# Attention and channel mix on one core: probabilities transposed by DMAs and VectorE, x's squares by way of DRAM, a new turn order on TensorE

## The chip, the cores and the metric

The kernel runs on one core of a Trainium2 chip. The metric is the device time of one execution in microseconds. Engines by name: TensorE (PE) multiplies matrices, VectorE (DVE), ScalarE (ACT) and GpSimd (POOL) do elementwise work, SyncE (SP) issues most DMAs. Each has a queue of its own that runs in order, and they wait for each other by semaphores.

## The reference

x has 16 items of 512 rows and 256 features. Each item is computed alone:

```
xn = (x - mean) / sqrt(var + 1e-5)                       # over the 256 features
k, q, v = xn @ Wk.T + bk,  xn @ Wq.T + bq,  xn @ Wv.T + bv
p = softmax(causal(q @ k.T / 16));   attn = p @ v        # 512 x 512, lower triangle
x_prev = xn shifted down by one row (zeros first)
xr = mu_r * xn + (1 - mu_r) * x_prev;   xk likewise with mu_k
mix = sigmoid(xr @ Wr.T) * (relu(xk @ Wkf.T) ** 2 @ Wvf.T)
out = x + attn + mix
```

## The kernel before

The kernel is written straight for the five engines, each with its queue and its semaphores by hand. Line numbers are those of the kernel before.

**Precision.** A product of two fp32 tensors is made of three passes in fp32r (three_passes, L219 to L224): every operand is split into a high part (_hi, rounded, written by ScalarE) and a low part (_lo, the rest, a subtraction on VectorE or GpSimd). So each intermediate tensor costs one pass on ScalarE and one on VectorE or GpSimd before TensorE can use it.

**One item on TensorE (L387 to L399),** for b in 0 to 15: scores(b) (t against x, four row tiles, the longest first), transpose_x(b+1) for b + 1 < 2 alone, keys(b) (512 columns, two groups), transpose_probs(b) (ten 128x128 blocks of the lower triangle), gates(b), project_t(b+1), project_v(b+1), channel_mix(b), attention(b). t holds x times the product of Wq and Wk, so scores are one product. Ahead of the loop stand six warm-up products on zeros, the transposes of the weights, and t and v of item 0.

**Around it.** maxima (VectorE) adds the mask and takes row maxima from PSUM, exps (ScalarE) writes probs with row sums, transpose_probs puts the blocks through TensorE to PSUM, and pT_hi (ScalarE, L511) and pT_lo (VectorE, L661) split them for attention. weigh (L640) scales attention's result by 1/sum and adds x, on VectorE, as its last step of an iteration. GpSimd squares relu (act, L751), makes act_lo (L755), the low parts of the two mixes (L721), and adds the gated mix to x_all (L766). Then SP stores the item.

**x transposed.** From item 2 on xn doesn't go through TensorE. move_squares (L190) issues 16 DMAs that move 32-row blocks of xn to other partitions of SBUF, and one VectorE transpose in 32x32 squares (L550) finishes the job into xT in SBUF. From xT come x_hi (L430), x_lo (L562), diff = x less its predecessor (L558), and the mixes, mu times diff plus predecessor (L570), all in SBUF.

**PSUM.** There are eight banks of 512 columns. The bank tables at L35 to L49 say which step uses which; every step waits for the reader of its bank's last content, and much of the order above is set by that.

**SP's queue (L205 to L215)** per item: load of item b + 4, 16 DMAs for x's squares of b + 2 once xn is there, the store of item b once GpSimd has added.

Of the kernel before, what the change touches and what calls it, by code (L numbers as in the profile page):

```python
# [4 lines left out]
def attention_and_channel_mix_kernel(nc, x, Wk, bk, Wq, bq, Wv, bv, Wr, Wkf, Wvf, mu_r, mu_k, out):  # L5
# [10 lines left out]
    EPS = 1e-5  # L16
    UNIT = float(D) ** -0.5
    MASKED = -1e30
    WARM_UP = 6
# [15 lines left out]
    SCORES = {3: (3, 0), 2: (4, 0), 1: (2, 0), 0: (2, 256)}  # L35
    SCORE_ORDER = (3, 2, 1, 0)

    XT_BANK = (3, 4)
    BY_SQUARES = 2
    KEY_BANK = (5, 6)  # L40
    PROB_BANK = (7, 0, 1)
    GATE_BANK = (2, 5)
    T_BANK = (3, 4)
    V_BANK = (6, 2)
    FFN_BANK = (5, 7)
    ATTN_BANK = (0, 1)
    ATTN_ORDER = (3, 2, 1, 0)

    LAST_ATTN_BANK = {3: 1, 2: 0, 1: 3, 0: 4}  # L49

    ctx = ExitStack()
    with ctx:  # L52
# [8 lines left out]
        x_all = sb("x_all", [P, B, NT, D])  # L61
        xn = sb("xn", [P, NT, D])
        xT = sb("xT", [P, NC, S + 2])

        squares = sb("squares", [P, S // SQ, PAIR])
        x_hi, x_lo = sb("x_hi", [P, NC, S], F32R), sb("x_lo", [P, NC, S], F32R)
        x_first, t_first = sb("x_first", [P, NC, P]), sb("t_first", [P, NC, P])
        diff = sb("diff", [P, NC, S])
# [11 lines left out]
        gate = sb("gate", [P, NT, D])  # L80
# [5 lines left out]
        neg_max, row_sum, inv_sum = sb("neg_max", [P, NT]), sb("row_sum", [P, NT]), sb("inv_sum", [P, NT])  # L86
# [4 lines left out]
        raw = {n: sb(f"raw_{n}", [P, NC, D]) for n in ("q", "k", "v", "kf", "r", "vf")}  # L91
        QKV = {"q": 0, "k": 1, "v": 2}
        bias, shift = sb("bias", [P, 3, NC]), sb("shift", [P, 3, NC])
# [3 lines left out]
        scratch = {"q": gate[:, 0:2, :], "k": gate[:, 2:4, :], "v": relu[:, 0, :].rearrange("p (c o) -> p c o", o=D)}  # L97
# [3 lines left out]

        psum = ctx.enter_context(nc.psum_tensor("psum", [P, 8, 512], F32))
# [13 lines left out]

        def features(ap):

            return ap.rearrange("p (q c) -> p c q", c=NC)
# [6 lines left out]
        y_stored = sem("y_stored")  # L126
        w_loaded = {n: sem(f"w_loaded_{n}") for n in ("q", "k", "v", "kf", "r", "vf")}
        b_loaded = {n: sem(f"b_loaded_{n}") for n in ("q", "k", "v")}
        mu_loaded = sem("mu_loaded")
# [6 lines left out]
        xT_copied, x_hi_ready, x_lo_ready = sem("xT_copied"), sem("x_hi_ready"), sem("x_lo_ready")  # L136
        x_first_ready = sem("x_first_ready")
        diff_ready = sem("diff_ready")
# [19 lines left out]
        w_whole_ready, mix_w_lo_ready = sem("w_whole_ready"), sem("mix_w_lo_ready")  # L158

        W_BANK = {"kf": 0, "m": 5, "v": 2, "r": 1, "vf": 7}  # L160
        W_AT = {n: i + 1 for i, n in enumerate(W_BANK)}
        ATTN_W_AT = {"m": 1, "v": 2}
        MIX_W_AT = {"kf": 1, "r": 2, "vf": 3}
        W_SCALE = {"m": 1.0, "v": 1.0, "kf": 1.0, "r": 1.0, "vf": 0.5}
# [10 lines left out]
        def _(sp):  # L175
# [11 lines left out]
            def load(b):  # L187
                sp.dma_start(x_all[:, b, :, :], x_v[b]).then_inc(x_loaded[b], 16)

            def move_squares(b):  # L190
# [3 lines left out]
                to = squares[:, :, :].rearrange("p (t a) e -> p a t e", a=NB)  # L194
                for a in range(NB):
                    for g in range(NB):
                        sp.dma_start(to[g * SQ:(g + 1) * SQ, a],
                                     xn[a * SQ:(a + 1) * SQ, :, g * PAIR:(g + 1) * PAIR]).then_inc(squares_moved, 16)
# [6 lines left out]
            for b in range(B - 1):  # L205
                if b + 4 < B:
                    load(b + 4)
                if b + 2 < B:
                    move_squares(b + 2)
                sp.wait_ge(y_ready, 2 * b + 2)  # L210
                sp.dma_start(out_v[b], x_all[:, b, :, :]).then_inc(y_stored, 16)
            for n, i in enumerate(ATTN_ORDER):
                sp.wait_ge(attn_added, 4 * (B - 1) + n + 1)
                sp.dma_start(out_v[B - 1, :, i, :], x_all[:, B - 1, i, :]).then_inc(y_stored, 16)
            sp.wait_ge(y_stored, 16 * (B - 1 + NT))  # L215

        @block.tensor
        def _(pe):
# [10 lines left out]
            def transpose_x(b):  # L229
                pe.wait_ge(xn_ready, 4 * b + 4)  # L230
                if b > 0:

                    pe.wait_ge(exp_ready, 4 * b - 2)
                for c in range(NC):
# [3 lines left out]
                    last.then_inc(xT_ready, 1)  # L238

            def project_t(b):  # L240
                pe.wait_ge(x_lo_ready, 2 * b + 2)
                if b == 0:
                    pe.wait_ge(xT_copied, NC)
                else:

                    pe.wait_ge(exp_ready, 4 * b - 2)
                    if b < BY_SQUARES:
                        pe.wait_ge(x_hi_ready, 2 * b + 2)
                        pe.wait_ge(xT_copied, 2 * b + 2)
# [5 lines left out]
            def project_v(b):  # L255
                if b > 0:

                    pe.wait_ge(relu_ready, 2 * b)
                for i in range(NT):
                    if i == 2 and b > 0:  # L260
                        pe.wait_ge(tanh_ready, 2 * b - 1)
# [13 lines left out]

            pe.wait_ge(zeroed, 1)
            for _ in range(WARM_UP):
                nc.tensor.matmul(psum[:, 7, 0:2 * P], probs[:, 0:P], probs[:, 0:2 * P], start=True, stop=True)
            pe.wait_ge(consts_ready, 4)
            pe.wait_ge(w_loaded["kf"], 16)  # L280
            transpose_w("kf")
            pe.wait_ge(w_shifted["q"], 2)
# [507 lines left out]
```

## Time and profile before

| | us |
|---|---|
| median of 3 runs | 387.54 (386.21 to 388.44) |
| the profiled execution, its own time | 387.87 |
| its span, first to last instruction | 386.1 |
| TensorE busy | 374.4 |
| VectorE busy | 328.4 |
| ScalarE busy | 236.5 |
| GpSimd busy | 242.5 |
| granted TensorE clock, mean over the span | 0.987 |

The profiled execution's time is its span and 1.8 us around it. Busy times are sums over the whole span; each engine's queue is in order, so an engine that is busy for less than the span has waited somewhere, which says nothing yet about who sets the end. In the views below a row has its start in us from the start of the span, its length in us, the engine, the line, the operation, the tiles, the count of instructions merged into it, and in brackets the idle time before it and what ended that.

### The profile page before, as it was taken

Reading aid. Unit: us, or ns where it says so; the run is one execution under the profiler, and the core shown is the slowest. Engines: PE = TensorE matmul, PEld = TensorE weight load, DVE = VectorE, ACT = ScalarE, POOL = GpSimd, SP = SyncE. Lnnn points to the kernel's source line nnn. Section 1 sums busy time; section 2 is a strip of 40 time slices with the busy share of each in tenths; the row PEclk is TensorE's granted clock in tenths of the full one; section 3 lists DMA queues with packets and bytes.
Section 4 is the critical chain, followed back from the end, with each engine's and each line's share of the span. In section 5 each row is a group of like instructions: output and inputs, shape, how many; then the busy total and the mean of one; then the engine's idle time right before and its main releaser. Section 6 shows DMA issues by size and latency. Waiting matters only on the chain.

```text
span 386.1 us, 7170 instructions
## 1 busy us (share of the span) xinstructions
PE 374.4 (97%) x2580; PEld 348.3 (90%) x2580; DVE 328.4 (85%) x639; ACT 236.5 (61%) x521; POOL 242.5 (63%) x179
## 2 busy tenths in 40 slices
PE   6888999999999999999999999999999999999986
PEld 4778999989999998999999899999989999999986
DVE  2897969989798988979798898979889897978744
ACT  4488739394683939467393947749293774928370
POOL 6357556765657686565668656566865656676650
PEclk9698999999999999999999999999999999999999
DMA  7600131232412213231321323132132112130011
GB/s 217 200 20 1 36 104 37 45 110 48 117 31 80 71 41 111 48 117 34 83 65 39 110 49 115 36 89 61 37 115 49 58 35 75 22 81 11 0 56 54
DMA packets 51043, 26.16 MB, mean 68 GB/s; under 512 B 33088, under 2 KB 51008, under 8 KB 51008
## 3 DMA queue, kind: packets, MB, share of 16 engines
q1 hardware_dynamic: 50304, 25.18, 24.0%
q10 hardware_dynamic: 544, 0.52, 0.4%
q8 instruction: 20, 0.33, 0.4%
q0 software_dynamic: 160, 0.01, 0.2%
q14 instruction: 15, 0.12, 0.1%
HBM read 9.97 MB, written 8.39 MB: 48 GB/s over the span
## 4 chain that ended last, share of the span: by engine, by line
PE 92%; ACT 3%; DMA 2%; DVE 1%; POOLq 1%; POOL 0%; issue 0%; DVEq 0%
PE psum L221 28%; PE psum L223 28%; PE psum L222 28%; PE psum L345 4%; PE psum L313 2%; DMA bias<-in_L_attn_bk 2%; PE psum L286 1%; PE psum L236 1%; POOLq L52 1%; ACT xn L441 1%; ACT pT_hi L511 0%; ACT probs L491 0%; ACT mixr_hi L448 0%; ACT v_hi L459 0%; POOL bias L690 0%
## 5 line engine op out<-in xcount | busy, mean ns | idle before, releaser
L491 ACT ACTIVATE probs<-psum,neg_max 128x512 f32<-128x512 f32 (+1 forms) x64 | 33.5, 530 | 108.3 <-DVE neg_max L635 108.3
L751 POOL TENSOR_TENSOR act<-relu 128x512 f32<-128x512 f32 x32 | 51.7, 1634 | 59.2 <-ACT relu L498 59.2
L715 POOL TENSOR_TENSOR rstd<-var_eps,neg_half 128x4 f32<-128x4 f32 x16 | 16.3, 1020 | 54.0 <-DVE var_eps L545 54.0
L755 POOL TENSOR_TENSOR act_lo<-act,act_hi 128x512 fp32r<-128x512 f32 x32 | 47.5, 1508 | 1.1 <-ACT act_hi L514 1.1
L570 DVE SCALAR_TENSOR_TENSOR mixk<-diff,mu_k,xT 128x512 f32<-128x512 f32 x32 | 46.2, 1481 | 0.0
L223 PE MATMUL psum<-v_hi,pT_lo 128*128 128x256 f32 x160 | 45.3, 283 | 0.0
L221 PE MATMUL psum<-v_hi,pT_hi 128*128 128x256 f32 x160 | 45.3, 283 | 0.0
L222 PE MATMUL psum<-v_lo,pT_hi 128*128 128x256 f32 x160 | 45.3, 283 | 0.0
L721 POOL TENSOR_TENSOR mixk_lo<-mixk,mixk_hi 128x1024 fp32r<-128x1024 f32 x16 | 38.6, 2412 | 9.0 <-ACT mixk_hi L448 9.0
L721 POOL TENSOR_TENSOR mixr_lo<-mixr,mixr_hi 128x1024 fp32r<-128x1024 f32 x16 | 38.5, 2408 | 0.0
L766 POOL TENSOR_TENSOR x_all<-x_all,gate 128x512 f32<-128x512 f32 x30 | 38.0, 1291 | 0.0
L221 PE MATMUL psum<-w_hi_vf,act_hi 128*128 128x256 f32 x128 | 35.9, 281 | 1.2 <-POOL act_lo L755 1.2
L221 PE MATMUL psum<-w_hi_r,mixr_hi 128*128 128x256 f32 x128 | 37.1, 290 | 0.0
L221 PE MATMUL psum<-w_hi_v,x_hi 128*128 128x256 f32 x128 | 35.9, 280 | 0.0
L222 PE MATMUL psum<-w_lo_r,mixr_hi 128*128 128x256 f32 x128 | 35.8, 280 | 0.0
L223 PE MATMUL psum<-w_hi_v,x_lo 128*128 128x256 f32 x128 | 35.8, 280 | 0.0
L223 PE MATMUL psum<-w_hi_r,mixr_lo 128*128 128x256 f32 x128 | 35.7, 279 | 0.0
L222 PE MATMUL psum<-w_lo_v,x_hi 128*128 128x256 f32 x128 | 35.7, 279 | 0.0
L223 PE MATMUL psum<-w_hi_vf,act_lo 128*128 128x256 f32 x128 | 35.7, 279 | 0.0
L222 PE MATMUL psum<-w_lo_vf,act_hi 128*128 128x256 f32 x128 | 35.7, 279 | 0.0
L643 DVE SCALAR_TENSOR_TENSOR x_all<-psum,inv_sum,x_all 128x256 f32<-128x256 f32 x64 | 28.0, 478 | 6.7 <-PE psum L223 5.7
L562 DVE SCALAR_TENSOR_TENSOR x_lo<-xT,x_hi 128x512 fp32r<-128x512 f32 x30 | 19.5, 689 | 16.1 <-ACT x_hi L430 15.0
(124 smaller groups left out, 1275.0 us busy)
## 6 DMA issues: line engine op xcount, KB each, us to landing
x_all<-in_L_attn_x SPq DMA_DIRECT2D x15, 512.0 KB, 4.6
out<-x_all SPq DMA_DIRECT2D x15, 512.0 KB, 3.2
squares<-xn SPq DMA_DIRECT2D x224, 32.0 KB, 1.9
x_all<-in_L_attn_x SPq DMA_DIRECT2D x2, 256.0 KB, 3.9
out<-x_all SPq DMA_DIRECT2D x4, 128.0 KB, 1.7
raw_q<-in_L_attn_Wq ACTq DMA_DIRECT2D x1, 256.0 KB, 3.7
raw_k<-in_L_attn_Wk ACTq DMA_DIRECT2D x1, 256.0 KB, 4.7
raw_kf<-in_L_ffn_W_k SPq DMA_DIRECT2D x1, 256.0 KB, 5.8
```

The source lines that it names most:

```text
L221: nc.tensor.matmul(dst, s_hi, m_hi, start=(n == 0), stop=False)
L222: nc.tensor.matmul(dst, s_hi, m_lo, start=False, stop=False)
L223: last = nc.tensor.matmul(dst, s_lo, m_hi, start=False, stop=(n == len(parts) - 1))
L491: nc.scalar.activation(probs[:, PROB_AT[i]:PROB_AT[i] + (i + 1) * P], score_tile(i, (i + 1) * P), ACT.Exp, bias=neg_max[:, i:i + 1], accum ...
L562: nc.vector.scalar_tensor_tensor(out=x_lo[:, c, :], in0=whole, scalar=UNIT, in1=f32(x_hi[:, c, :]), op0=ALU.add, op1=ALU.subtract).then_in ...
L570: last = nc.vector.scalar_tensor_tensor(out=dst[:, c, :], in0=diff[:, c, :], scalar=mu[m][:, c:c + 1], in1=xT[:, c, 0:S], op0=ALU.mult, op ...
L643: nc.vector.scalar_tensor_tensor(out=x_all[:, b, i, :], in0=attn_tile(b, i), scalar=inv_sum[:, i:i + 1], in1=x_all[:, b, i, :], op0=ALU.mu ...
L715: nc.gpsimd.tensor_tensor(rstd[:, :], var_eps[:, :], neg_half[:, :], ALU.pow).then_inc(rstd_ready, 1)
L721: nc.gpsimd.tensor_tensor(lo[:, :, :], whole[:, :, :], f32(hi[:, :, :]), ALU.subtract).then_inc(lo_ready, 1)
L751: nc.gpsimd.tensor_tensor(act[:, o, :], relu[:, o, :], relu[:, o, :], ALU.mult).then_inc(act_ready, 1)
L755: nc.gpsimd.tensor_tensor(act_lo[:, o, :], act[:, o, :], f32(act_hi[:, o, :]), ALU.subtract).then_inc(act_lo_ready, 1)
L766: nc.gpsimd.tensor_tensor(x_all[:, b, two, :], x_all[:, b, two, :], gate[:, two, :], ALU.add).then_inc(y_ready, 1)
```

## The change

- **Probabilities.** transpose_probs stays on TensorE for the last item alone. For the others SP issues 16 DMAs after exps(b) (move_probs): each takes 32 partitions by ten blocks of 32 columns (128 bytes) from probs to prob_squares, a part of the raw weights' buffer. Three VectorE transposes in 32x32 squares write them to PSUM, where pT_hi and pT_lo find them as before.
- **x's squares.** xn is written to a DRAM tensor by one DMA (write_rows), and four DMAs read it back (read_squares, 512 pieces of 256 bytes each) once the write has landed. The VectorE transpose now writes to PSUM (banks 3 and 4), and x stays there: x_hi, x_lo and the mixes read PSUM. xT and diff are gone. The predecessor's share (1 - mu) * x_prev is written by ScalarE (prevk, prevr), and VectorE adds mu * x to it.
- **Turns.** TensorE runs keys, gates, t, v, channel_mix, scores of the next item, attention. So scores(b+1) come ahead of attention(b). VectorE's weigh(b-1) moves to the next iteration's start, GpSimd's add_mix(b-1) too, ahead of act; ScalarE's exps(b+1) move to the end of iteration b, normalise behind tanh.
- **Buffers.** x_all has 12 slots for 16 items, gate and inv_sum are double, banks are dealt anew.
- **Head.** Nine warm-ups and four more later in place of six; biases are loaded as rows and transposed by TensorE; half of item 0's normalisation goes to ScalarE; low parts of all weights are VectorE's, read from PSUM.

The core of the diff:

```diff
@@ SP @@
+            def move_probs(b):
+                sp.wait_ge(exp_ready, 4 * b + 4)
+                if b == 0:
+
+                    sp.wait_ge(w_ready, len(W_AT))
+                else:
+                    sp.wait_ge(pT_ready, 3 * b)
+                for a in range(NB):
+                    for g in range(NB):
+                        sp.dma_start(by_row_group(prob_squares)[g * SQ:(g + 1) * SQ, :, a],
+                                     by_row_group(probs[:, :])[a * SQ:(a + 1) * SQ, :, g]).then_inc(prob_squares_moved, 16)
+
+            def write_rows(b):
                 sp.wait_ge(xn_ready, 4 * b + 4)
                 if b > BY_SQUARES:
+                    sp.wait_ge(squares_moved, 16 * NB * (b - BY_SQUARES))
+                sp.dma_start(xn_rows, xn[:, :, :].rearrange("p t d -> p (t d)")).then_inc(xn_written, 16)
+
+            def read_squares(b):
+                sp.wait_ge(xn_written, 16 * (b - BY_SQUARES + 1))
+                if b > BY_SQUARES:
                     sp.wait_ge(xT_made, b - BY_SQUARES)
...
+                for g in range(NB):
+                    sp.dma_start(squares[g * SQ:(g + 1) * SQ, :, :].rearrange("r (t a) e -> r t a e", a=NB),
+                                 xn_rows.rearrange("(a r) (t g e) -> g r t a e", a=NB, g=NB, e=PAIR)[g]).then_inc(squares_moved, 16)
...
-            for b in range(B - 1):
+            for b in range(B):
                 if b + 4 < B:
                     load(b + 4)
+                if b + 1 < B:
+                    move_probs(b)
+                if b > 0:
+                    sp.wait_ge(y_ready, 2 * b)
+                    sp.dma_start(out_v[b - 1], x_all[:, (b - 1) % SLOTS, :, :]).then_inc(y_stored[b - 1], 16)
                 if b + 2 < B:
...
+                    write_rows(b + 2)
+                    read_squares(b + 2)
@@ TensorE @@
             def channel_mix(b):
+                pe.wait_ge(act_lo_ready, 2 * b + 2)
...
+                pe.wait_ge(mixr_ready, min(b + 2, B))
...
+            scores(0)
+            transpose_x(1)
             for b in range(B):
                 following = b + 1 < B
...
                 keys(b)
...
                 gates(b)
                 if following:
                     project_t(b + 1)
                     project_v(b + 1)
+                else:
+                    transpose_probs(b)
                 channel_mix(b)
+                if following:
+                    scores(b + 1)
                 attention(b)
@@ ScalarE @@
+            def weigh_previous(b, c):
 
                 sc.wait_ge(mixr_ready, b)
...
+                sc.wait_ge(x_lo_ready, 2 * b + c + 1)
+                nc.scalar.activation(prevk[:, c, 1:S], psum[:, XT_BANK[c], 0:S - 1], ACT.Copy, scale=mu_left["k"][:, c:c + 1])
+                nc.scalar.activation(prevr[:, c, 1:S], psum[:, XT_BANK[c], 0:S - 1], ACT.Copy,
+                                     scale=mu_left["r"][:, c:c + 1]).then_inc(prev_ready, 1)
@@ VectorE, one iteration @@
+                if following:
+                    for c in range(NC):
+                        lower_x(b + 1, c)
+                if b > 0:
+                    dv.wait_ge(inv_ready, b)
+                    weigh(b - 1)
+                dv.wait_ge(exp_ready, 4 * b + 4)
...
                 if following:
                     for c in range(NC):
...
+                        mix(b + 1, c)
+                    if b + 3 < B:
+                        statistics(b + 3)
+                    lower_t(b + 1)
+                    lower_v(b + 1)
+                    transpose_prob_squares(b)
...
                 if following:
...
+                    maxima(b + 1)
...
+                if b + 2 < B:
+                    transpose_squares(b + 2)
@@ VectorE, new @@
+            def transpose_prob_squares(b):
+                dv.wait_ge(prob_squares_moved, 16 * NB * NB * (b + 1))
+
+                if b > 0:
+                    dv.wait_ge(attn_added, 4 * b)
+                for g, (lo, hi) in enumerate(PROB_GROUPS):
+                    if g == 2:
+                        dv.wait_ge(v_lo_ready, 2 * b + 4)
+                    nc.vector.transpose(psum[:, PROB_BANK[g], 0:hi - lo], prob_squares[:, lo:hi]).then_inc(pT_ready, 1)
```

## Rows read from the trace of the kernel before

**Rows 1.** The page, part 1: busy us, share, instructions of each engine.

```profile
PE 374.4 (97%) x2580; PEld 348.3 (90%) x2580; DVE 328.4 (85%) x639; ACT 236.5 (61%) x521; POOL 242.5 (63%) x179
```

**Rows 2.** The chain that ended last by time: start us, us, engine, line.

```profile
54.60 0.44 PE psum L313 x4
...
57.86 1.09 PE psum L345 x10
...
368.20 0.44 PE psum L313 x4
```

**Rows 3.** TensorE's timeline: first product of channel_mix, attention, scores, keys.

```profile
201.65 0.28 PE L221 MATMUL psum<-w_hi_vf,act_hi 128*128 128x256 f32 x1
...
204.47 0.29 PE L221 MATMUL psum<-v_hi,pT_hi 128*128 128x256 f32 x1
...
208.08 0.40 PE L221 MATMUL psum<-t_hi,x_hi 128*128 128x512 f32 x1
...
211.60 0.48 PE L221 MATMUL psum<-mixk_hi,w_hi_kf 128*128 128x512 f32 x1
```

**Rows 4.** The timeline of SP's queue: a weight load in the head, x's squares.

```profile
2.25 0.47 SPq L180 DMA_DIRECT2D raw_v<-in_L_attn_Wv  x1
...
198.36 10.92 SPq L197 DMA_DIRECT2D squares<-xn  x16
```

**Rows 5.** DMA issues by line: count, KB each, us from issue to landing.

```profile
out<-x_all SPq DMA_DIRECT2D x15, 512.0 KB, 3.2
squares<-xn SPq DMA_DIRECT2D x224, 32.0 KB, 1.9
```

**Rows 6.** The timeline of VectorE in one period.

```profile
189.48 0.43 DVE L633 TENSOR_TENSOR psum<-psum,mask 128x256 f32<-128x256 f32 x1 [0.26 <-PE psum L313]
...
190.49 1.23 DVE L550 STREAM_TRANSPOSE xT<-squares 128x1024 f32<-128x1024 f32 x1
...
194.07 2.06 DVE L558 TENSOR_TENSOR diff<-xT 128x1024 f32<-128x1024 f32 x1
196.06 1.61 DVE L661 TENSOR_TENSOR pT_lo<-psum,pT_hi 128x512 fp32r<-128x512 f32 x3
...
206.18 1.28 DVE L674 SCALAR_TENSOR_TENSOR gate<-gate,psum 128x512 f32<-128x512 f32 x2
207.37 1.78 DVE L643 SCALAR_TENSOR_TENSOR x_all<-psum,inv_sum,x_all 128x256 f32<-128x256 f32 x4
209.66 0.30 DVE L633 TENSOR_TENSOR psum<-psum,mask 128x128 f32<-128x128 f32 x1 [0.51 <-PE psum L223]
```

**Rows 7.** The timeline of ScalarE: end of the fourth exp, a high part.

```profile
191.32 0.20 ACT L491 ACTIVATION_READ_ACCUMULATOR probs<-psum,neg_max 128x1 f32 x1
...
202.34 1.05 ACT L448 ACTIVATE mixk_hi<-mixk 128x1024 fp32r<-128x1024 f32 x1
```

**Rows 8.** GpSimd's timeline: act, act_lo, add in the loop; last item.

```profile
193.69 3.34 POOL L751 TENSOR_TENSOR act<-relu 128x512 f32<-128x512 f32 x2 [3.63 <-ACT relu L498]
197.00 3.00 POOL L755 TENSOR_TENSOR act_lo<-act,act_hi 128x512 fp32r<-128x512 f32 x2
...
209.94 2.53 POOL L766 TENSOR_TENSOR x_all<-x_all,gate 128x512 f32<-128x512 f32 x2
...
371.29 2.04 POOL L751 TENSOR_TENSOR act<-relu 128x512 f32<-128x512 f32 x2 [3.72 <-ACT relu L498]
374.00 2.53 POOL L755 TENSOR_TENSOR act_lo<-act,act_hi 128x512 fp32r<-128x512 f32 x2 [0.67 <-ACT act_hi L514]
```

**Rows 9.** TensorE's head: timeline, then window (length, busy, PEclk, DMA share, GB/s).

```profile
1.10 5.18 PE L278 MATMUL psum<-probs 128*128 128x256 f32 x12 [1.10 <-POOL probs L693]
...
10.49 3.75 PE L286 MATMUL psum<-raw_q,raw_k 128*128 128x256 f32 x8 [2.09 <-DVE raw_k L603]
...
30.22 1.95 PE L236 MATMUL psum<-ident,xn 128*128 128x128 f32 x8 [1.89 <-ACT probs L491]
...
10.00:11.00 1.00, 0.51 (x1) 0.50 1.09 342
```

More of the change, by code:

```diff
@@ L79, in attention_and_channel_mix_kernel @@
         act_hi, act_lo = sb("act_hi", [P, NC, S], F32R), sb("act_lo", [P, NC, S], F32R)
-        gate = sb("gate", [P, NT, D])
+        gate = [sb(f"gate{n}", [P, NT, D]) for n in range(2)]
         stats = sb("stats", [P, NT, 6])
@@ L385, in attention @@
                         last.then_inc(attn_ready, 1)
+            scores(0)
+            transpose_x(1)
             for b in range(B):
                 following = b + 1 < B
-                scores(b)
-                if b + 1 < BY_SQUARES:
-                    transpose_x(b + 1)
                 keys(b)
-                transpose_probs(b)
                 gates(b)
@@ L454, in upper_t, with upper_v @@
                     nc.scalar.activation(t_hi[:, d, :], psum[:, T_BANK[d], :], ACT.Copy).then_inc(t_hi_ready, 1)
-            def upper_v(b):
-                for h in range(2):
+            def upper_v(b, halves=range(2)):
+                for h in halves:
                     sc.wait_ge(v_ready, 2 * b + h + 1)
@@ L526, in _ @@
                     upper_mix(b + 1, mixr, mixr_hi, mixr_ready, mixr_hi_ready, gate_ready)
+                for g, (lo, hi) in enumerate(PROB_GROUPS):
+                    sc.wait_ge(pT_ready, 3 * b + g + 1)
+                    nc.scalar.activation(pT_hi[:, lo:hi], psum[:, PROB_BANK[g], 0:hi - lo], ACT.Copy).then_inc(pT_hi_ready, 1)
+                if following:
+                    exps(b + 1)
         @block.vector
@@ L567, in mix @@
                 if b > 0:
-                    dv.wait_ge(lo_ready, b)
-                for c in range(NC):
-                    last = nc.vector.scalar_tensor_tensor(out=dst[:, c, :], in0=diff[:, c, :], scalar=mu[m][:, c:c + 1],
-                                                          in1=xT[:, c, 0:S], op0=ALU.mult, op1=ALU.add)
-                last.then_inc(ready, 1)
+                    dv.wait_ge(mixk_lo_ready, b)
+                k = nc.vector.scalar_tensor_tensor(out=mixk[:, c, :], in0=psum[:, XT_BANK[c], :], scalar=mu["k"][:, c:c + 1],
+                                                   in1=prevk[:, c, :], op0=ALU.mult, op1=ALU.add)
@@ L673, in _ @@
                     dv.wait_ge(ffn_ready, 2 * b + h + 1)
-                    nc.vector.scalar_tensor_tensor(out=gate[:, two, :], in0=gate[:, two, :], scalar=1.0, in1=by_tile(FFN_BANK[h]),
-                                                   op0=ALU.add, op1=ALU.mult).then_inc(ffn_gated, 1)
-                if not following:
-                    for h in range(2):
-                        two = slice(2 * h, 2 * h + 2)
-                        dv.wait_ge(ffn_gated, 2 * b + h + 1)
-                        nc.vector.tensor_tensor(x_all[:, b, two, :], x_all[:, b, two, :], gate[:, two, :],
-                                                ALU.add).then_inc(ffn_added, 1)
-                    dv.wait_ge(ffn_added, 2)
@@ L684, in _ @@
-                dv.wait_ge(inv_ready, b + 1)
-                weigh(b)
+                    nc.vector.scalar_tensor_tensor(out=gate[b % 2][:, two, :], in0=gate[b % 2][:, two, :], scalar=1.0,
+                                                   in1=by_tile(FFN_BANK[h]), op0=ALU.add, op1=ALU.mult).then_inc(ffn_gated, 1)
+                if b + 2 < B:
+                    transpose_squares(b + 2)
+            for h in range(2):
+                two = slice(2 * h, 2 * h + 2)
+                dv.wait_ge(ffn_gated, 2 * (B - 1) + h + 1)
+                nc.vector.tensor_tensor(x_all[:, (B - 1) % SLOTS, two, :], x_all[:, (B - 1) % SLOTS, two, :], gate[(B - 1) % 2][:, two, :],
+                                        ALU.add).then_inc(ffn_added, 1)
```

392 lines of the change are left out of this document (196 added, 196 removed).

## The prediction

> **What bounds the kernel now.** I read the page first: TensorE is busy for 97% of the span, VectorE 85%, GpSimd 63%, ScalarE 61% [rows 1]. The chain of work that ended last is the second view. From item 1 on it is TensorE alone. The same place of an item, the end of its scores just before keys, comes at 54.60 us for item 1 and at 368.20 us for item 15, so one item takes 313.60 / 14 = 22.40 us, to the hundredth, and the waits show no idle time of TensorE in between. The ten transposes of the probabilities take 1.09 us of each period [rows 2]. TensorE's timeline gives the other stages: channel_mix 2.82 us (201.65 to 204.47), attention 3.61, scores 3.52 [rows 3]. Keys, gates, t and v are what is left: 22.40 - 1.09 - 2.82 - 3.61 - 3.52 = 11.36 us. So a period can shrink only if matmul work goes, and only down to the loop that is next.
>
> **The sum, TensorE's part.** transpose_probs leaves TensorE for items 0 to 14 and stays for item 15. The period's floor becomes 22.40 - 1.09 = 21.31 us. Items 1 to 14 give 14 x 1.09 = 15.3 us; item 0 lies in the head, below. No matmul is added in the loop. scores moves one turn ahead of attention and transpose_x keeps its count: both are free on TensorE as long as the loops below stay under 21.31 us.
>
> **Loop of the probabilities (new).** exps(b), 16 DMAs, three VectorE transposes, pT_hi, pT_lo, then maxima(b+1) behind them on VectorE, then exps(b+1). The wait for prob_squares_moved stands on VectorE with pT_lo, maxima, gate and the transpose of x's squares queued behind it, and attention on TensorE waits for pT_lo. The nearest row to the 16 DMAs is the squares of x: 16 issues in 10.92 us, 0.683 each, and 1.9 us from issue to landing [rows 4, 5]. The 16th lands 15 x 0.683 + 1.9 = 12.1 us after exps. Three transposes of 1280 columns at 1.23 us per 1024 are 1.5 us; then pT_lo three times, 1.61; pT_hi of the first group lies beside the later transposes: 3.1 us, with 0.1 to 0.2 for hand-overs 3.3 [rows 6]. From the first mask add (209.66) to the end of the fourth exp (191.32 + 0.20 + 22.40 = 213.92) 4.3 us [rows 6, 7]. Loop: 12.1 + 3.3 + 4.3 = 19.7 us, under 21.31 by 1.6. It binds from 0.79 us per issue and takes back the whole gain from 0.86.
>
> What one new issue costs isn't in the trace: its pieces are 128 bytes, 320 in a DMA, where the squares have 256 bytes and 128 in a DMA. Lower bound: 0.47 us for a weight load, which has 256 pieces of 1 KB [rows 4]. Upper bound: in proportion to the pieces, 0.683 x 320 / 128 = 1.7 us. I take 0.683, because the loads issue twice as many pieces in less time than the squares, so the count of pieces isn't what costs. The queue share of 16 engines' time doesn't limit either: 20 pieces per engine and DMA have 34 ns each before 0.683 us is full.
>
> Against this change speaks the Trainium skill, "DMA: Bandwidth & Descriptors", section "Rules for kernel authors": many small transfers should be joined, and under 64 KB one pays mostly overhead; its anatomy section puts about 2 us of fixed cost on each DMA. The landing of 1.9 us agrees, but the 16 issues of 0.683 us run one behind the other [rows 4, 5], so it is paid once. Were it paid for each, the loop would be 16 x 1.9 + 7.6 = 38 us and the kernel 367.3 + 14 x 16.7, near 601 us. I give that 1 in 100.
>
> **Loop through VectorE, ScalarE and GpSimd.** This one needs care, since weigh(b) now stands in the next iteration, behind gate, the squares' transpose and x_lo, and GpSimd's add_mix stands ahead of act. I lay the queues out from v's end on TensorE = 0. v_hi 0.8 (0.2 hand-over and 0.6, a little over half of the 1.05 us that ScalarE takes for 1024 columns). mixk_hi and mixr_hi at 1.05 each: 2.9 [rows 7]. pT_hi, pT_lo: 3.5, 5.1. Scores(b+1) end at 2.82 + 3.52 = 6.34, the third mask add comes 0.28 later, and 1.01 us from it to the next VectorE work: 7.6. gate two times 1.28: 8.9. Squares' transpose 1.23: 10.1 [rows 6]. x_first and x_hi of both halves about 1.5, x_lo 0.64 (half of gate's pair): 12.3 [rows 6, 7]. First two of weigh 0.9: 13.2. add_mix 2.53: 15.7. act two times 2.04: 17.8; act_lo two times 2.53: 20.3 us [rows 8]. channel_mix(b+1) wants act_lo at 21.31, so 1.0 us is left.
>
> I take 2.04 and 2.53 from the last item, where GpSimd runs beside no VectorE work with two tensors in SBUF. In the steady loop the same pairs take 3.34 and 3.00 us, and diff beside them takes 2.06 [rows 6, 8]. The change deletes diff, and its mix reads x from PSUM. With the old durations the chain is 22.1 us, 0.8 over the floor. The trace leans to the short ones: add_mix takes 2.53 us beside the mask adds and weigh, which read PSUM, no more than two passes take in the last item [rows 8].
>
> **x's squares through DRAM.** On SP the row write, a wait for it and four reads replace 16 issues. On the same clock exps(b+1) end 2.04 us after that third mask add (189.48 to 191.52 today [rows 6, 7]), so exps(b) end at 6.62 + 2.04 - 21.31 = -12.7; the 16 issues last until -1.7; the store of b-1 and the row write follow at -1.3. The write lands 3.2 us after its issue, as a store does, and about 1.7 later behind that store: 3.6 [rows 5]. Four reads: 3 x 0.68 + 1.9 = 7.6; with 512 pieces each perhaps 2.7 more, 10.3. VectorE wants them at 8.9 and can spare 1.0: 9.9. One us too late would hold every second turn, 0.5 us per period. The load of b+5 and SP's next wait come after, at 6 to 9, with exps at 8.7: near but free.
>
> **Other edits.** VectorE loses diff (2.06 us) and the mixk passes beside GpSimd, and gains 1.5 us of transposes: its sum falls to about 19 of 21.31 us. ScalarE gains four prev copies, some 2 us, and drops none on a path: about 17 of 21.31. Normalise behind tanh costs nothing: xn is wanted only at -1.3. The deeper buffers (two gates, 12 slots of x) cost nothing.
>
> **Head and tail.** Today transpose_x(1) waits 1.89 us for exps at 28.3 to 30.2 us, then its eight transposes take 1.95 us, where ten take 1.09 in the loop: half the pace, and the first keys follow at it [rows 2, 9]. The new order runs it straight behind scores(0), and keys wait only for their exp: about 3.0 us. Item 0's transposes: 1.1. Ahead of that, nine warm-ups and four more (26 instructions of 0.43 us, from twelve in 5.18) stand before the product of Wq and Wk, which takes 3.75 us at 0.50 clock today, with eight transposes of 1.7 behind it. If all stays at 1.2 GHz the product starts about 2.5 us later and I lose 2; at 2.4 GHz product and transposes take half, and x_lo no longer waits behind the xT copies: 3.3 us won. I take 0.9. Head: 3.0 + 1.1 + 0.9 = 5.0 us, ends 2.1 and 7.4. Tail: act_hi stands ahead of pT_hi, 0.3.
>
> The profiled execution of before took 387.87 us (span 386.1), 0.33 above the median of 387.54. **387.87 - 15.3 - 5.0 - 0.3 = 367.3 us.**
>
> **Rivals.** (A) Forecast: TensorE stays the bound, period 21.3 to 21.45, head within its ends: 364.5 to 372 us, chance 0.56. (B) A second chain sets a period between the floors: act_lo late by old GpSimd durations (22.1 us, +11: 378), or the squares landing at 11 (1.1 late, half of it each period, +8: 375). For it: only 1.0 us is left in a long chain. Against: the PSUM operands. 372 to 382 us, chance 0.28. (C) Slower than before: the 128-byte DMAs issue slowly. The period is 15 x issue + 9.5; at 1.0 us it is 24.5, and the time 367.3 + 14 x 3.15 = 411 us. It decides from 0.86 us per issue (22.4). For it: three times the pieces of any issue to compare, short pieces on both sides. Against: the loads. Chance 0.11, the rule above 0.01 with it. (D) The transposes go but SP, VectorE and GpSimd together give back just that, no change: 0.04. Within 0.5%, about what a measurement of this kernel can tell from no change, lies only a small stretch of B and D.
>
> **How the numbers follow.** Time 367.3, case A. The range takes A with its head and most of B: 363 to 379. Left out: C, D and the ends, about 0.2. Faster by over 0.5%: A and B, 0.84. Within: 0.04. Slower: 0.12.
>
> **What would show it.** Right: keys of following items 21.31 us apart in the chain; no TensorE wait for act_lo, pT_lo or keys; act pairs at 2.0 us; 16 issues in under 11.5 us. B shows as TensorE waiting for act_lo in each turn, and then whether GpSimd's durations or the squares' landing came last. C shows as 16 issues over 13.7 us and attention waiting for pT_lo. The head shows in when keys(1) start (55.0 today, 50.0 expected) and in its clock.

## The result, and the profile after

The changed kernel takes 368.08 us (median of 4 runs, 367.49 to 368.81) against 387.09 us for the kernel before beside it: ratio 0.9509, 95% interval 0.9485 to 0.9532. Its profiled execution took 367.49 us with a span of 365.7, so 20.4 us are to be accounted for against the 387.87 us of the profiled execution of before. Medians leave out executions in a slower state, and one run below (four more DMAs ahead) was profiled only in such an execution (436.88 us at a granted clock of 0.755), so no trace of it is read. First the page, part 1, the answer to [rows 1]:

```profile
PE 359.5 (98%) x2446; PEld 334.9 (92%) x2446; DVE 312.2 (85%) x672; ACT 271.3 (74%) x608; POOL 210.6 (58%) x175
```

TensorE still bounds the kernel; it lost 14.9 us of work. GpSimd fell by 32 us and ScalarE rose by 35. The chain that ended last, at the end of the scores, answers to [rows 2]:

```profile
66.11 0.44 PE psum L369 x4
87.50 0.44 PE psum L369 x4
...
344.50 0.44 PE psum L369 x4
```

Items follow each other at 21.39 us (66.11 to 87.50), two of them 0.1 or 0.2 later. On the mean from item 2 to item 15 it is (344.50 - 66.11) / 13 = 21.41, where 22.40 less the transposes made 21.31. From item 1 to item 2 it took 22.0 (TensorE's timeline has the same place at 43.93 and 65.95): there the chain leaves TensorE and runs through SP's first sixteen issues, VectorE's transposes, x_all's add and act_lo. SP's queue, the answer to [rows 4]:

```profile
197.58 10.81 SPq L222 DMA_DIRECT2D raw_w<-probs  x16
208.44 0.60 SPq L251 DMA_DIRECT2D out<-x_all  x1
209.14 0.45 SPq L229 DMA_DIRECT2D xn_rows<-xn  x1
212.92 2.61 SPq L236 DMA_DIRECT2D raw_qk<-xn_rows  x4
215.57 0.63 SPq L211 DMA_DIRECT2D x_all<-in_L_attn_x  x1
218.68 0.59 SPq L222 DMA_DIRECT2D raw_w<-probs  x1
```

Sixteen issues in 10.81 us, 0.68 each (10.5 to 11.6 us in the other items): the price that rival C rested on is that of x's squares. The turn ends at 216.20 and the next begins at 218.68, so SP has 2.5 us to spare, and between 1.2 and 2.8 in the other items that end with a load of x. The landings, the answer to [rows 5]:

```profile
raw_w<-probs SPq DMA_DIRECT2D x240, 40.0 KB, 2.0
...
xn_rows<-xn SPq DMA_DIRECT2D x14, 512.0 KB, 3.8
raw_qk<-xn_rows SPq DMA_DIRECT2D x56, 128.0 KB, 3.0
```

VectorE's timeline, the answer to [rows 6]:

```profile
198.31 1.26 DVE L613 STREAM_TRANSPOSE psum<-raw_qk 128x1024 f32<-128x1024 f32 x1 [0.52 <-DMA raw_qk<-xn_rows]
...
203.96 0.74 DVE L629 SCALAR_TENSOR_TENSOR mixr<-psum,mu_r,prevr 128x512 f32<-128x512 f32 x1
...
210.23 1.28 DVE L644 TENSOR_TENSOR v_lo<-psum,v_hi 128x512 fp32r<-128x512 f32 x2
211.42 1.64 DVE L711 STREAM_TRANSPOSE psum<-raw_w 128x512 f32<-128x512 f32 x3
213.16 1.62 DVE L744 TENSOR_TENSOR pT_lo<-psum,pT_hi 128x512 fp32r<-128x512 f32 x3
```

The probabilities' three transposes follow v_lo without a wait: they had landed. The squares of x had not: VectorE waits 0.52 us for them here, in about every second item. GpSimd's timeline, the answer to [rows 8]:

```profile
202.62 2.54 POOL L817 TENSOR_TENSOR x_all<-x_all,gate 128x512 f32<-128x512 f32 x2 [7.52 <-DVE x_all L716]
205.11 2.05 POOL L828 TENSOR_TENSOR act<-relu 128x512 f32<-128x512 f32 x2
207.11 2.54 POOL L832 TENSOR_TENSOR act_lo<-act,act_hi 128x512 fp32r<-128x512 f32 x2
```

The act pair takes 2.05 us in the steady loop where it took 3.34, and act_lo ends at 209.65, 0.3 us before channel_mix starts at 209.94 (in the next item, where VectorE did not wait for the squares, 0.96 us: 230.38 and 231.34). TensorE's head, the answer to [rows 9]: first the timeline, then windows (stretch, length, busy time of PE, PEld, DVE, ACT and POOL, granted clock, DMA share, GB/s):

```profile
1.10 6.28 PE L316 MATMUL psum<-probs 128*128 128x256 f32 x18 [1.10 <-POOL probs L771]
...
9.77 1.08 PE L336 MATMUL psum<-raw_qk 128*128 128x256 f32 x4
...
15.38 0.50 PE L266 MATMUL psum<-x_hi,w_hi_m 128*128 128x512 f32 x1 [1.12 <-DVE w_lo_m L649]
```

```profile
10.00:13.00 3.00, 3.00 (x18) 2.48 (x17) 0.98 (x4) 1.28 (x5) 0.00 (x0) 1.00 0.47 146
30.00:33.00 3.00, 3.00 (x24) 2.87 (x23) 2.93 (x12) 3.00 (x7) 1.01 (x1) 1.00 0.40 66
```

The granted clock is 1.00 (2.4 GHz) in both, where before had 0.50 from 10 to 16 us and from 30 to 33. The first t starts at 15.38 (18.25 before). The first product of keys of item 1 and of item 15, before and then after:

```profile
54.80 0.48 PE L221 MATMUL psum<-mixk_hi,w_hi_kf 128*128 128x512 f32 x1
...
368.40 0.48 PE L221 MATMUL psum<-mixk_hi,w_hi_kf 128*128 128x512 f32 x1
```

```profile
48.13 0.39 PE L266 MATMUL psum<-mixk_hi,w_hi_kf 128*128 128x512 f32 x1
...
348.37 0.39 PE L266 MATMUL psum<-mixk_hi,w_hi_kf 128*128 128x512 f32 x1
```

(The 55.0 of the prediction is the end of the scores' last products in the chain, 54.60 + 0.44. The timeline has keys start at 54.80, and both kernels are compared by that.)

The account of the 20.4 us: 6.7 in the head (54.80 to 48.13), 13.4 in the 14 items behind it (313.6 to 300.2 between the keys of item 1 and those of item 15), 0.4 in the tail (17.7 to 17.3 from the keys of item 15 to the end of the span). The loop was to give 15.3. The missing 1.9 are 14 times the 0.08 by which a period is longer than 21.31, 0.46 from item 1 to item 2, and 0.28 in the two later items.

### The profile page after: what moved, and what is told of

The parts are those of the page before. It is cut to its first block, busy times and chain, and to the rows that moved or that the text cites. A ratio compares the mean times of both kernels' runs of the same rounds, so it can differ in the third digit from the quotient of the medians.

```text
span 365.7 us, 7258 instructions
## 1 busy us (share of the span) xinstructions
PE 359.5 (98%) x2446; PEld 334.9 (92%) x2446; DVE 312.2 (85%) x672; ACT 271.3 (74%) x608; POOL 210.6 (58%) x175
## 4 chain that ended last, share of the span: by engine, by line
PE 85%; DVE 6%; SPq 3%; issue 2%; POOL 2%; DMA 1%; ACT 0%; DVEq 0%; POOLq 0%
PE psum L266 27%; PE psum L268 27%; PE psum L267 27%; SPq L222 3%; PE psum L316 2%; PE psum L369 2%; DVE neg_max L698 1%; DMA raw_w<-probs 1%; POOL act_lo L832 1%; POOL x_all L817 0%; DVE psum L711 0%; DVE psum L696 0%; DVE pT_lo L744 0%; DVE mixk L625 0%; DVE stats L598 0%
## 5 line engine op out<-in xcount | busy, mean ns | idle before, releaser
L266 PE MATMUL psum<-v_hi,pT_hi 128*128 128x256 f32 x160 | 46.5, 291 | 0.0
L832 POOL TENSOR_TENSOR act_lo<-act,act_hi 128x512 fp32r<-128x512 f32 x32 | 40.7, 1297 | 0.0
L828 POOL TENSOR_TENSOR act<-relu 128x512 f32<-128x512 f32 x32 | 32.8, 1046 | 6.1 <-ACT relu L556 6.1
L266 PE MATMUL psum<-w_hi_r,mixr_hi 128*128 128x256 f32 x128 | 36.0, 282 | 0.0
L499 ACT ACTIVATE xn<-x_all,shift_x,rstd 128x256 f32<-128x256 f32 x62 | 33.1, 665 | 0.0
L618 DVE SCALAR_TENSOR_TENSOR x_lo<-psum,x_hi 128x512 fp32r<-128x512 f32 x32 | 21.5, 691 | 13.3 <-ACT x_hi L481 13.3
L266 PE MATMUL psum<-t_hi,x_hi 128*128 128x512 f32 (+2 forms) x96 | 32.6, 339 | 0.1
L744 DVE TENSOR_TENSOR pT_lo<-psum,pT_hi 128x512 fp32r<-128x512 f32 (+1 forms) x48 | 25.8, 590 | 7.9 <-ACT pT_hi L586 6.9
```

Source lines behind the costliest of these rows:

```text
L266: nc.tensor.matmul(dst, s_hi, m_hi, start=(n == 0), stop=False)
L499: nc.scalar.activation(xn[:, t, :], x_all[:, b % SLOTS, t, :], ACT.Identity, bias=shift_x[:, t:t + 1], scale=rstd[:, t:t + 1]).then_inc(xn ...
L618: nc.vector.scalar_tensor_tensor(out=x_lo[:, c, :], in0=psum[:, XT_BANK[c], :], scalar=UNIT, in1=f32(x_hi[:, c, :]), op0=ALU.add, op1=ALU. ...
L744: nc.vector.tensor_tensor(pT_lo[:, lo:hi], psum[:, PROB_BANK[g], 0:hi - lo], f32(pT_hi[:, lo:hi]), ALU.subtract).then_inc(pT_lo_ready, 1)
L828: nc.gpsimd.tensor_tensor(act[:, o, :], relu[:, o, :], relu[:, o, :], ALU.mult).then_inc(act_ready, 1)
L832: nc.gpsimd.tensor_tensor(act_lo[:, o, :], act[:, o, :], f32(act_hi[:, o, :]), ALU.subtract).then_inc(act_lo_ready, 1)
```

## The experiments

All start from the changed kernel. Each is compared with the kernel before on its own chip, whose medians lie between 386.2 and 387.6 us, so a difference of 1 us between two of these runs says little by itself; there the periods in the traces decide.

**Probabilities transposed by TensorE, in the new order.** What is all the rest worth without the DMAs?

```diff
-                if b + 1 < B:
-                    move_probs(b)
...
                 channel_mix(b)
                 if following:
+                    transpose_probs(b)
                     scores(b + 1)
...
-                    transpose_prob_squares(b)
```

> The changed kernel with one part undone: the probabilities of all items go through TensorE again, right behind channel_mix, and SP's 16 DMAs and VectorE's three transposes are gone; turns, x's squares through DRAM and x in PSUM stay. If TensorE's matmul time is the bound, the period is 21.40 + 1.09 = 22.49 us and the time 368.1 + 15 x 1.09 = 384.4 us. If the new turn order or x in PSUM had brought the gain, the time stays under 375 us. The 256-column stages (gates, v, channel_mix) now take 2.86 to 2.88 us where they took 2.83 and 2.82: if the DMA traffic causes that, they come back to 2.83; if not, they stay.

383.69 us, ratio 0.9915 (0.9887 to 0.9942). The chain, at the scores' end of two items:

```profile
338.10 0.45 PE psum L367 x4
...
360.60 0.44 PE psum L367 x4
```

The period is 22.50, the 21.39 of the changed kernel and 1.1. 383.69 - 368.08 = 15.6 us of the gain hang on the moved transposes alone (15 x 1.09 is 16.4). The rest is the head less a slower loop: keys of item 1 start at 49.38 us and not at 54.80, 5.4 won, and 14 periods of 22.5 and not 22.40 give 1.5 of it back. The 256-column stages kept the slower pace here too (below), so the 240 new DMAs don't cause it.

**x's squares by 16 DMAs again.** Is the way through DRAM needed?

```diff
-                    write_rows(b + 2)
-                    read_squares(b + 2)
+                    move_squares(b + 2)
```

(move_squares issues 16 DMAs from xn to squares, as line 197 of the kernel before did.)

> The changed kernel with x's squares moved by 16 DMAs inside SBUF as before, behind the 16 of the probabilities. SP then issues 32 x 0.66 + 0.6 + 0.6 = 22.4 us in each period. If SP's issue time is what the way through DRAM saves, the period is 22.4 us or more and the time 382 to 390 us. If the cover is wide, as a rival holds, it stays within 2 us of 368.

394.99 us, ratio 1.0227 (1.0189 to 1.0264): slower than before. SP's timeline:

```profile
191.95 11.41 SPq L222 DMA_DIRECT2D raw_w<-probs  x16
...
204.11 10.48 SPq L238 DMA_DIRECT2D raw_qk<-xn  x16
...
215.33 11.84 SPq L222 DMA_DIRECT2D raw_w<-probs  x16
```

SP issues without a pause, and its turn of 23.4 us (191.95 to 215.33) is the period: 394.99 - 368.08 is 1.9 us per item. VectorE waits 37.6 us in all for the squares. That is above the range expected, which took 0.66 us per issue, 22.4 a turn: sixteen issues took 10.5 to 12.1 us here, 0.69 each on the mean (0.68 in the changed kernel), and the small gaps between groups come on top. The detour through DRAM is what pays for the probabilities' DMAs.

**x in SBUF.** The transposed squares go to an SBUF tile, and ScalarE and VectorE read x from it.

```diff
-                nc.vector.transpose(psum[:, XT_BANK[0]:XT_BANK[1] + 1, :]...
+                nc.vector.transpose(xT[:, :, :]...
...
-in0=psum[:, XT_BANK[c], :]
+in0=x_whole(b, c)
```

> The changed kernel with VectorE's transpose of x's squares written to SBUF in place of PSUM, so that both mixes on VectorE read two tensors in SBUF while GpSimd runs act. If GpSimd's long act pairs of the kernel before (3.34 us) came from such VectorE work beside them, act pairs go from 2.05 to about 3.3 us, act_lo comes about 1.3 us later, which is 1.0 over the 0.3 us of cover, and the period is 22.0 to 22.4 us, the time 377 to 383. If the durations came from something else, nothing moves.

388.16 us, ratio 1.0038 (1.0023 to 1.0054): the whole gain is gone. VectorE's, then GpSimd's timeline:

```profile
215.35 1.78 DVE L634 SCALAR_TENSOR_TENSOR mixr<-xT,mu_r,prevr 128x512 f32<-128x512 f32 x1
```

```profile
213.59 2.99 POOL L822 TENSOR_TENSOR x_all<-x_all,gate 128x512 f32<-128x512 f32 x2 [8.41 <-DVE x_all L721]
216.54 2.93 POOL L833 TENSOR_TENSOR act<-relu 128x512 f32<-128x512 f32 x2
219.44 2.95 POOL L837 TENSOR_TENSOR act_lo<-act,act_hi 128x512 fp32r<-128x512 f32 x2
```

With both inputs of a mix in SBUF the pass takes up to 1.78 us and not 0.74, and GpSimd's three pairs 8.87 and not 7.13. TensorE then waits for act_lo in every item from 1 to 14 (14.5 us in the twelve of items 2 to 13), period 22.8. I had charged act alone; add and act_lo lengthen as well. The Trainium skill, "SBUF — State Buffer", section "SBUF: two separate sides", says that a VectorE operation with two SBUF inputs and a GpSimd operation that reads SBUF exclude each other from a shared port pair; the trace agrees: 1.78 is 0.74 and one GpSimd pass of 1.0 (half of act's 2.05).

**The store behind x's squares.**

```diff
-                if b > 0:
-                    sp.wait_ge(y_ready, 2 * b)
-                    sp.dma_start(out_v[b - 1], x_all[:, (b - 1) % SLOTS, :, :]).then_inc(y_stored[b - 1], 16)
                 if b + 2 < B:
                     write_rows(b + 2)
                     read_squares(b + 2)
+                if b > 0:
+                    sp.wait_ge(y_ready, 2 * b)
+                    sp.dma_start(out_v[b - 1], x_all[:, (b - 1) % SLOTS, :, :]).then_inc(y_stored[b - 1], 16)
```

> The changed kernel with SP's store of item b-1 issued behind the row write and the reads of x's squares. The squares then land about 1.2 us earlier, VectorE's wait for them (4.5 us in all) goes. If TensorE is the bound, only the stall of 0.8 us at item 2 can go: 367.3 to 368.1 us. If the squares' way is the bound (0.5 us per period), the time falls by 3 us or more.

367.13 us, ratio 0.9494 (0.9471 to 0.9517). VectorE no longer waits for the squares (0.2 us in all, 4.5 before the edit), and the period stays 21.39 (195.26 to 216.66 to 238.05 at the scores' end), now in every item from 2 on: what went are the 0.28 us of the two longer ones. The stall from item 1 to item 2, which was expected to go, stays (21.87 us from keys to keys, 21.85 in the changed kernel). The squares' lateness cost no more than the 1 us of the two medians' difference, which their spreads don't separate.

**Four more DMAs behind, and ahead of, the probabilities'.** Which loop is near its limit, SP's or that of the probabilities? (move_probs with the added lines behind its loops; for the second run they stand ahead of them.)

```diff
+                for g in range(4):
+                    sp.dma_start(by_row_group(spare)[g * SQ:(g + 1) * SQ, :, 0],
+                                 by_row_group(probs[:, :])[0:SQ, :, g]).then_inc(spare_moved, 16)
```

> The changed kernel with four more DMAs of the same form (into a spare tensor, so nothing of the result changes) behind the 16 of the probabilities. They delay the store, the row write and the reads of x's squares by 4 x 0.665 = 2.66 us, and the probabilities not at all. In the changed kernel VectorE waits 0.52 us for the squares in half of the turns and act_lo comes 0.3 us ahead of channel_mix. If the squares' way is the nearest loop to the bound, 2.66 - 0.3 = 2.4 us too late in every second turn give 1.2 us per period, 368.1 + 14 x 1.2 = 385 us. If there is wide cover (rival), the time stays under 371 us.

> The same four DMAs ahead of the 16, so that probabilities and squares both come 2.66 us later. The probabilities' loop is 12.2 + 3.3 + 4.0 = 19.5 us in the trace of the changed kernel and would be 22.2, 0.8 over 21.40. If the squares' way stays the nearest, the time is that of the run with the four behind, 383 to 387 us. If the probabilities' loop is nearer, this run is 5 us or more slower than that one.

384.99 us behind (ratio 0.9955, 0.9926 to 0.9984) and 387.54 ahead (1.0013, 0.9989 to 1.0037). Four issues, together 2.8 us on the mean, that nobody waits for cost 16.9 us, 1.2 per item: SP's queue, with 1.2 to 2.8 us to spare, is the next bound of this kernel. VectorE's wait list:

```profile
DVE psum L620 <- DMA raw_qk<-xn_rows: 25.5, 13, 3.1
```

It is x's squares that come late, at the end of SP's turn, not the probabilities (one wait of 1.9 us, in the head). The 385 us expected came out, but by luck: the squares are late in 13 turns and not in every second one, and the periods scatter between 21.4 and 23.9 us (25.4 once). Ahead costs 2.5 us more, 0.2 per item: just over the 383 to 387 for the squares' way and short of the 5 us for the probabilities' loop. What the 0.2 are stays open.

**The warm-ups as before (six, and none behind kf).**

```diff
-    WARM_UP = 9
-    KEEP_WARM = 4
+    WARM_UP = 6
+    KEEP_WARM = 0
```

> The changed kernel with six warm-ups and none later, as before the change. If the added products keep the granted clock at 1.00 through the head, without them the product of Wq and Wk and the first t run at 0.50 and the time rises by 2 to 5 us (370 to 373 us). Rival: the bias rows alone shortened the gap on TensorE enough, the clock stays, and with the queue shorter by 3 us of products the time falls by up to 1 us.

368.45 us, ratio 0.9524 (0.9492 to 0.9557): neither. TensorE's timeline, and from the chain of the kernel before the wait that held its product of Wq and Wk:

```profile
8.66 1.51 PE L336 MATMUL psum<-raw_qk 128*128 128x256 f32 x4 [0.85 <-DVE raw_qk L663]
...
15.50 0.50 PE L266 MATMUL psum<-x_hi,w_hi_m 128*128 128x512 f32 x1 [1.07 <-DVE w_lo_m L649]
```

```profile
2.25 6.66 DMA bias<-in_L_attn_bk
```

The clock drops (0.55 granted from 10 to 13 us) and the product takes 1.5 us a half and not 1.1, but the first half starts 1.1 us sooner, and the first t waits for w_lo_m either way: 15.50 against 15.38. The fourteen further warm-up instructions (seven products) buy 0.1 us. The 2.9 us that the head gains ahead of t lie elsewhere. Two edits bear on them. The bias landed at 8.9 us before, and the product behind it started at 10.49; as rows the biases come sooner, and the product starts at 9.77, here at 8.66. And x's transposes stood behind the whole product (14.04 us) in the kernel before, where t then waited for ScalarE's copy xT; they stand between its halves now (10.69, here 9.97), so that VectorE computes x_lo at 13.44 and not at 15.76. No run takes the two apart.

**Probabilities through DRAM: one write, four reads.**

```diff
-                for a in range(NB):
-                    for g in range(NB):
-                        sp.dma_start(by_row_group(prob_squares)...
+                sp.dma_start(prob_rows, probs[:, :]).then_inc(probs_written, 16)
+                sp.wait_ge(probs_written, 16 * (b + 1))
+                for g in range(NB):
+                    sp.dma_start(by_row_group(prob_squares)[g * SQ:(g + 1) * SQ],
+                                 prob_rows.rearrange("(a r) (n g e) -> g r n a e", a=NB, g=NB, e=SQ)[g])
```

> The changed kernel with the probabilities moved by one write to DRAM and four reads (1280 pieces of 128 bytes each) in place of 16 DMAs inside SBUF. By the rows of the changed kernel the write lands after about 3.8 us, the reads take 3 x 0.65 of issue and have 320 pieces per engine, about 18 ns each, 5.8 us: 0.6 + 3.8 + 5.8 + 1.5 = 11.7 us, against 12.2. TensorE stays the bound: 367 to 369.5 us. If small pieces read from DRAM cost much more than inside SBUF, the loop passes 21.4 us from 14.1 us on and the time rises over 372.

367.08 us, ratio 0.9490 (0.9464 to 0.9516). SP's timeline:

```profile
196.85 0.33 SPq L222 DMA_DIRECT2D prob_rows<-probs  x1
199.79 3.61 SPq L225 DMA_DIRECT2D raw_w<-prob_rows  x4
...
209.78 2.61 SPq L239 DMA_DIRECT2D raw_qk<-xn_rows  x4
212.43 0.63 SPq L213 DMA_DIRECT2D x_all<-in_L_attn_x  x1
218.24 0.33 SPq L222 DMA_DIRECT2D prob_rows<-probs  x1
```

The probabilities' transfers leave SP after 6.6 us (196.85 to 203.40) in place of 10.8. SP's turn ends at 213.06 and the next begins at 218.24, 5.2 us to spare in place of 2.5, and yet the time moves by 1 us at most: TensorE was hardly idle, so mostly room was won. Every period from item 1 on is 21.39 or 21.40 us from keys to keys, the one from item 1 to item 2 too.

**GpSimd squares relu's first half twice.** How much cover has act_lo?

```diff
+                    if o == 0:
+                        nc.gpsimd.tensor_tensor(act[:, o, :], relu[:, o, :], relu[:, o, :], ALU.mult).then_inc(squared, 1)
+                        gp.wait_ge(squared, b + 1)
```

> GpSimd computes the square of relu's first half twice, the second time behind the first: one more pass of about 1.05 us ahead of act_lo in each item, 1.1 with its semaphore. Theory (from the trace of the changed kernel: act_lo ends 0.3 us ahead of channel_mix): the pass sticks out by 0.8, the period becomes 22.2 us, 14 x 0.8 = 11: 379 us, and TensorE waits for act_lo in each item. Rival (the cover is still 1.0 us, as forecast): it sticks out by 0.1: 369.5 us. Second rival (the chain is held by VectorE's wait for x's squares, which would move with it): 368 to 370 us.

373.55 us, ratio 0.9661 (0.9617 to 0.9705), between all three. The chain at the scores' end:

```profile
175.69 0.46 PE psum L370 x4
197.39 0.46 PE psum L370 x4
219.75 0.45 PE psum L370 x4
```

The period is 21.69 from item 4 on (but one of 22.36, with a wait of 0.78 us for x's squares), and the added pass with its hand-over takes 1.15 (163.66 to 164.81 on GpSimd's timeline). So the loop without it closes in about 20.6 us, against the 20.3 of the prediction and the 21.39 of TensorE: 0.8 us of cover. The 0.3 that the expectation took from one item holds only in those where the squares are late.

**The operands' addresses.** The stages of 256 columns that read the weights run slower than before, whatever surrounds them. First one 32-byte buffer ahead of the weights:

```diff
+        pad = sb("pad", [P, 8])
         w_hi = {n: sb(f"w_hi_{n}", [P, NC, D], F32R) for n in ("m", "v", "kf", "r", "vf")}
```

> A 32-byte buffer is put ahead of the split weights in SBUF; nothing else changes. TensorE's stages with 256 columns (gates, v, channel_mix) take 2.86 to 2.88 us in the changed kernel and 2.82 to 2.83 in the one before, also where no DMA runs beside them. In the changed kernel the x, mix and act buffers start at multiples of 64 bytes and the weights 32 bytes past one; before, all of them were 32 past one. Theory: a stationary and a moving operand that differ by 32 bytes in this way cost the 0.09 us per item. Then channel_mix takes 2.82 to 2.83 us, the period is 21.31 in place of 21.39, and the time about 1.2 us under the changed kernel's: 366.9 us. Rival: the pace comes from something else (the banks, the order of the stages): period 21.39, 368.1 us.

368.68 us, ratio 0.9544 (0.9518 to 0.9569). The theory of the 32 bytes falls: the period is 21.40 in most items. But the pace did change, from 0.37 and 0.35 in turn to an even 0.36. So the second run restores every address modulo 1024:

```diff
+        pad_x = sb("pad_x", [P, 8])
         x_hi, x_lo = sb("x_hi", [P, NC, S], F32R), sb("x_lo", [P, NC, S], F32R)
...
+        pad_w = sb("pad_w", [P, 248])
         w_hi = {n: sb(f"w_hi_{n}", [P, NC, D], F32R) for n in ("m", "v", "kf", "r", "vf")}
```

> Two unused buffers are put into the changed kernel's SBUF, 32 bytes ahead of the x halves and 992 bytes ahead of the split weights; nothing else changes. All operands of TensorE then start at the same address modulo 1024 bytes as in the kernel before (160 for the x, mix, act, t, v and probabilities' halves, 224 for the weights; the changed kernel has 128 and 224, the run with the one 32-byte buffer 128 and 256). In channel_mix three matmuls of 256 columns start 0.352 us apart in the kernel before, 0.37 and 0.35 in turn in the changed kernel, and 0.36 throughout with the one buffer. Theory: the pace hangs on the operands' addresses. Then 0.352 again, channel_mix 2.82 us, period 21.31, and 14 to 16 x 0.09 = 1.3 us less than the changed kernel: 366.8 us. Rival: it hangs on something else that the change moved (PSUM banks, what stands around the stage): 0.36 on the mean, period 21.39, 368.1 us or, as with the one buffer, 368.7.

367.73 us, ratio 0.9511 (0.9474 to 0.9548). Every third start of channel_mix in the changed kernel and in this one (with one buffer they stand at 211.34, 211.70, 212.06), and then this one's chain:

```profile
209.94 0.29 PE L266 MATMUL psum<-w_hi_vf,act_hi 128*128 128x256 f32 x1
...
210.31 0.28 PE L266 MATMUL psum<-w_hi_vf,act_hi 128*128 128x256 f32 x1
...
210.66 0.29 PE L266 MATMUL psum<-w_hi_vf,act_hi 128*128 128x256 f32 x1
```

```profile
210.78 0.28 PE L268 MATMUL psum<-w_hi_vf,act_hi 128*128 128x256 f32 x1
...
211.13 0.28 PE L268 MATMUL psum<-w_hi_vf,act_hi 128*128 128x256 f32 x1
```

```profile
172.81 0.46 PE psum L371 x4
195.65 0.44 PE psum L371 x4
216.93 0.44 PE psum L371 x4
...
344.61 0.44 PE psum L371 x4
```

Three matmuls start 0.35 us apart again, and from 216.93 to 344.61 six items take 127.68 / 6 = 21.28 us each: the pace hangs on the addresses, and TensorE's floor is the forecast one. The time did not follow. Item 172.81 to 195.65 took 22.84, 1.56 more: VectorE waits 2.43 us for x's squares there. The row write (issued at 165.59) let the reads go only at 171.28, 5.7 us and not 3.8, but that is not all: in the changed kernel the same write took as long (165.62 to 171.31), VectorE waited 1.03 us, and the period was 21.49, 0.1 more. Here the reads also landed 1 us later (VectorE starts at 178.01 and not at 177.05), for a reason that the traces don't show. One such item gives back nearly the 14 x 0.11 us.

**The three together:** the probabilities and the order of the store as above, and the 32-byte buffer.

> Three edits together: probabilities written to DRAM once and read back in four DMAs, the store of y behind the transfers of x's squares, and the 32-byte buffer ahead of the weights. The two runs with the first and the second edit alone gave 367.08 and 367.13 us against 368.08. TensorE was never idle in either loop, so if the periods' length is TensorE's own pace, the two together bring no more than each: 367.0 us, and with the buffer, if the pace comes from it, 365.8. If their gains add and the buffer brings nothing: 366.1. If the three disturb each other (the store behind the rows moved later): over 367.

366.86 us, ratio 0.9492 (0.9467 to 0.9516), with a period of 21.40 from item 1 on: the pace that the 32-byte buffer alone had, not the 21.28 of the restored addresses. Lowest median of all, but not separable from 367.08 and 367.13. Restored addresses with the probabilities through DRAM, which would bring both the 21.28 and squares that come in time, were not tried.

## Why the prediction came out

The forecast of 367.3 us lies 0.8 under the median and 0.2 under the profiled execution. Its mechanism held: TensorE stays the bound, with ten transposes less per item. Point by point, by its own steps:

- **TensorE's part.** Mechanism right, the term of 15.3 us mis-sized: 13.4. The floor of 21.31 us assumed that matmuls keep their pace; the changed addresses cost 0.08 to 0.11 per period (restored: 21.28), at least 1.2 in 14 items, and three longer items the other 0.7.
- **Loop of the probabilities.** Issues of 0.683 taken, 0.68 measured, with 128-byte pieces; landing 1.9 taken, 2.0 measured. VectorE starts the transposes when v_lo is done and never waits for them in the loop. The pieces' number didn't matter for the issue, and rival C fell with it; its sum at 1.0 us per issue should read 24.5 - 21.31 = 3.19 and 412 us, not 3.15 and 411. The 2 us of fixed cost per DMA in the Trainium skill, "DMA: Bandwidth & Descriptors", section "Anatomy of one DMA — SWDGE (gpsimd) path", are measured there for DMAs that GpSimd issues; these DMAs of SP have a landing of 2.0 us. It is paid once for the sixteen, since the next issue doesn't wait for a landing.
- **Loop through VectorE, ScalarE and GpSimd.** Durations right (2.05, 2.54, 2.54 us), loop 20.3 predicted and 20.6 measured by the extra pass. The reason given, x in PSUM, is shown by the run with x in SBUF; it was priced in the prediction at 22.1 us of loop and costs 22.8.
- **x's squares through DRAM.** Taken at 7.6 to 10.3 us after v's end, wanted at 8.9; VectorE wanted them at 9.33 and got them at 9.85 in the item shown (197.79 and 198.31, with channel_mix starting behind v at 188.46). So the wait was real in 7 of 14 items, 4.5 us in all, but the cover hid all of it but 0.28. SP's turn, laid out as 18.7 to 21.7 us (from exps at -12.7 to the load at 6 to 9), measured 18.6, and "near but free" held. What the step left out is a price for being near: the run with 16 DMAs for x and the one with four more show that SP binds next.
- **Head.** 5.0 predicted, 6.7 measured, inside 2.1 to 7.4. Its order part was right (4.1 predicted, 3.8 measured behind the first t: no idle stretch, no half clock at 30 us). The 0.9 for the first 18 us was 2.9: I took the warm-ups' clock for what decides between a loss of 2 and a gain of 3.3, but it is worth 0.1. The gain comes with the earlier biases and the order of x's transposes and x_lo, in shares that no run shows; the biases had no term in the sum.
- **Tail.** 0.3 predicted, 0.4 measured; TensorE's last transposes still wait 0.9 us for tanh.

Two errors of opposite sign, 1.9 too much for the loop and 1.7 too little for the head, cancel. That the total is nearer than its parts is luck.

## What to carry to other kernels

Before work moves from a busy engine to DMAs, add up the whole turn of the queue that issues them, waits included: here 18.6 of 21.4 us, and four further small issues per item took back nine tenths of the gain. What a tile's place does to the engines beside its reader can be worth as much as the work that is moved: x in PSUM instead of SBUF decided between 368 and 388 us. Where a sum rests on an unchanged matmul pace, leave room for new buffer addresses.

## What the runs showed of the hardware

- The rate of back-to-back matmuls of 256 columns hangs on where their operands start in SBUF: with halves at 160 and weights at 224 modulo 1024 bytes three start 0.352 us apart, with 128 and 224 they alternate between 0.37 and 0.35, with 128 and 256 they take 0.36. Which of the two operands it is, and the rule behind it, stay open.
- Issue time of a DMA on SP didn't follow the number of its pieces here: 320 pieces of 128 bytes took 0.68 us, as 128 pieces of 256 bytes. Reads of the probabilities from DRAM, with 1280 pieces of 128 bytes, took 0.90 each, and those of x's squares, with 512 of 256 bytes, 0.65.
- A VectorE pass with both inputs in SBUF took up to 1.78 us beside GpSimd and 0.74 with one input in PSUM, and GpSimd's own pairs grew from 2.05 to 2.93 us.
- A row write of 512 KB usually let its reads go after 3.8 us, but after 5.7 and 5.4 in the same two items of the changed kernel and of the run with restored addresses. The 5.7 stood with a period longer by 0.1 us in the one and by 1.56 in the other.
